# The inverse of each chunk of the delta rule in 32x32 tiles, by halves

## The edit

The chunk's triangle is split into two diagonal blocks of 32 tokens and the block beside them. The diagonal blocks (four to a partition column, at tile positions (0,0), (32,32), (64,64), (96,96)) are inverted as before, one power less; then the block beside the diagonal is computed from the block L of B K^T: LM = L times one half's inverse (`lm`), the other half's inverse transposed (`t0`), and the product of both (`of`). The inverse is put together in `bAt` by ScalarE, whose zero block is cleared once at the start.

```diff
-        lv = [["g1", "N1", "g2", "R1", "S", "P1"], ["n2", "N2", "r2", "R2"], ["j4", "R4", "P2", "n4", "N4"],
-              ["j8", "R8", "P3", "n8", "N8"], ["j16", "R16", "P4", "n16", "N16"], ["p5", "P5", "n32", "N32"],
-              ["p6", "At"]]
+        lv = [["g1", "N1", "g2", "R1", "S", "P1", "L"], ["n2", "N2", "r2", "R2"], ["j4", "R4", "P2", "n4", "N4"],
+              ["j8", "R8", "P3", "n8", "N8"], ["p4", "P4", "n16", "N16"], ["p5", "Ad"], ["lm", "LM", "t0", "T0"]]
...
-        return [[], ["tv", "bw", "X", "tk", "Kt"], [], ["ax", "U"], ["qw", "Qd"], ["su", "O", "ku", "W"], ["qs", "qr", "qq"]]
+        return [["of", "Ao"], ["tv", "bw", "X", "tk", "Kt"], [], ["ax", "U"], ["qw", "Qd"], ["su", "O", "ku", "W"], ["qs", "qr", "qq"]]
...
+def by_block(t, out, lhs, rhs):
+
+    for g in range(8):
+        for q in range(4):
+            h = slice(32 * q, 32 * q + 32)
+            mm = t.matmul(out(g)[h], lhs(g)[h], rhs(g)[h], start=True, stop=True, tile_position=(32 * q, 32 * q),
+                          skip_group_check=True)
+    return mm
+
+
+def of_tokens(t, out, lhs, rhs, pairs):
+
+    for g in range(8):
+        for p in range(2):
+            h = slice(64 * p, 64 * p + 64)
+            for i, j in pairs:
+                mm = t.matmul(out(g)[64 * p + 32 * i:64 * p + 32 * i + 32], lhs(g)[h, 32 * i:32 * i + 32],
+                              rhs(g)[h, 32 * j:32 * j + 32], start=True, stop=True,
+                              tile_position=(64 * p, 64 * p + 32 * i), skip_group_check=True)
+    return mm
...
-            by_head(t, lambda g: b[:, g, :], bf, kf).then_inc(C["b_im"].sem, 1)
+            of_tokens(t, lambda g: b[:, g, 0:32], bf, kf, ((0, 0), (1, 1))).then_inc(C["b_im"].sem, 1)
...
-            by_head(t, lambda g: J1[:, g, :].rearrange("a (i w) -> a i w", i=2), kf, bq).then_inc(C["b_im"].sem, 1)
+            of_tokens(t, lambda g: J1[:, g, 0:32], kf, bf, ((0, 0), (1, 1)))
+            of_tokens(t, lambda g: J1[:, g, 32:64], bf, kf, ((1, 0),))
+            by_head(t, lambda g: J1[:, g, 64:128], kf, qf).then_inc(C["b_im"].sem, 1)
...
-            by_head(t, lambda g: J1[:, g, :], N(1), RP(0)).then_inc(C["b_im"].sem, 1)
+            by_block(t, lambda g: J1[:, g, 0:64], N(1), RP(0)).then_inc(C["b_im"].sem, 1)
...
-        elif kind == "p6":
-            t.wait_ge(C["b_ia"].sem, B_AT["N32", n])
-            t.wait_ge(C["b_iv"].sem, B_AT["P5", n])
-            b = chunk_bank(ev, "b_iv", B_AT["At", n])
-            by_head(t, lambda g: b[:, g, :], N(1), P(0)).then_inc(C["b_im"].sem, 1)
+        elif kind == "lm":
+            t.wait_ge(C["b_ia"].sem, B_AT["Ad", n])
+            b = chunk_bank(ev, "b_ia", B_AT["LM", n])
+            for g in range(8):
+                for p in range(2):
+                    h0, h1 = slice(64 * p, 64 * p + 32), slice(64 * p + 32, 64 * p + 64)
+                    mm = t.matmul(b[h0, g, 0:32], b_L(K)[h1, g, :], b_At(K, n)[h1, g, 32:64], start=True, stop=True,
+                                  tile_position=(64 * p + 32, 64 * p), skip_group_check=True)
+            mm.then_inc(C["b_im"].sem, 1)
...
+        elif kind == "Ad":
+            s_.wait_ge(C["b_im"].sem, B_AT["p5", n])
+            if n < 2:
+                s_.wait_ge(C["b_in"].sem, 1)
+            for q in range(4):
+                h, c = slice(32 * q, 32 * q + 32), 32 * (q % 2)
+                last = s_.copy(b_At(K, n)[h, :, c:c + 32], heads(bank(K, B_BANK["p5", n]))[h, :, 0:32])
+            last.then_inc(C["b_ia"].sem, 1)
+        elif kind in ("LM", "T0"):
+            step, c = {"LM": ("lm", 0), "T0": ("t0", 32)}[kind]
+            s_.wait_ge(C["b_im"].sem, B_AT[step, n])
+            for p in range(2):
+                h = slice(64 * p, 64 * p + 32)
+                last = s_.copy(b_MQ(K)[h, :, c:c + 32], heads(bank(K, B_BANK[step, n]))[h, :, 0:32])
+            last.then_inc(C["b_ia"].sem, 1)
```

More of the change, by code:

```diff
@@ L54, in build_constants @@
         tmt[:, i, :] = np.where(r >= j, (r - j) / (tri0 + r), 0.0).T
-    low = np.tril(np.ones((CC, CC)), -1)
+    low = np.tril(np.ones((CC // 2, CC // 2)), -1)
     two = lambda x: np.concatenate([x, x], axis=0).astype(np.float32)
-    c["LOW"], c["UP"], c["I64"] = two(low), two(low.T), two(np.eye(CC))
+    four = lambda x: two(np.concatenate([x, x], axis=0))
+    c["LOW"], c["UP"], c["I32"], c["I64"] = four(low), four(low.T), four(np.eye(CC // 2)), two(np.eye(CC))
     c["ACOL"], c["WM1"] = two(a_all.T), two(w_all.T - 1.0)
@@ L107 @@
            ("bbbeta", "bbeta"), ("brms", "rmsw"))
-CONST_R = (("c_HALF", "cHALF"), ("c_LOW", "cLOW"), ("c_UP", "cUP"), ("c_I64", "cI64"), ("c_ACOL", "cACOL"),
+CONST_R = (("c_HALF", "cHALF"), ("c_LOW", "cLOW"), ("c_UP", "cUP"), ("c_I32", "cI32"), ("c_I64", "cI64"), ("c_ACOL", "cACOL"),
            ("c_WM1", "cWM1"))
@@ L901 @@
 ATTN_B_PLAN = attn_b_plan()
-B_CHANNEL = {"b_im": ("g1", "g2", "n2", "r2", "j4", "n4", "j8", "n8", "j16", "n16", "p5", "n32", "p6"),
[2 rows of a table removed]
+B_CHANNEL = {"b_im": ("g1", "g2", "n2", "r2", "j4", "n4", "j8", "n8", "p4", "n16", "p5", "lm", "t0", "of"),
[2 rows of a table added]
              "b_rm": ("tv", "bw", "tk", "ax", "qw", "su", "ku"), "b_rv": ("O", "W"), "b_ra": ("X", "Kt", "U", "Qd")}
@@ L929, in b_banks @@
             strip += 1
-        elif ev[0] in ("g1", "n2", "r2", "n4", "n8", "n16", "p5", "n32", "p6", "tv", "tk", "ax", "qt"):
+        elif ev[0] in ("g1", "n2", "r2", "n4", "n8", "p4", "n16", "p5", "lm", "t0", "of", "tv", "tk", "ax", "qt"):
             out[ev] = 2 + chunk % 2
@@ L945, in joint, with over_heads @@
     return a.rearrange("a (g w) -> a g w", w=128)
-def over_heads(a):
-    return a.unsqueeze(1).broadcast_to([128, 8, 64])
+def over_heads(a, w=64):
+    return a.unsqueeze(1).broadcast_to([128, 8, w])
 def b_ring(t, i, n, w):
@@ L982, in b_N, with b_L, b_MQ, b_At @@
 def b_N(K, level):
-    return heads(b_ring(K.bN, level, 2, 512))
+    return heads(b_ring(K.bN, level, 2, 512))[:, :, 0:32]
+def b_L(K):
+    return heads(b_ring(K.bN, 0, 2, 512))[:, :, 32:64]
 def b_RP(K, level):
-    return joint(b_ring(K.bRP, level, 2, 1024))
+    return joint(b_ring(K.bRP, level, 2, 1024))[:, :, 0:64]
+def b_MQ(K):
+    return joint(b_ring(K.bRP, 0, 2, 1024))[:, :, 64:128]
+def b_At(K, n):
+    return heads(b_ring(K.bAt, n, 2, 512))
 def b_st(K, r):
@@ L1106, in attn_b_t @@
         N = lambda level: (lambda g: b_N(K, level)[:, g, :])
-        R = lambda level: (lambda g: b_RP(K, level)[:, g, 0:64])
-        P = lambda level: (lambda g: b_RP(K, level)[:, g, 64:128])
+        R = lambda level: (lambda g: b_RP(K, level)[:, g, 0:32])
+        P = lambda level: (lambda g: b_RP(K, level)[:, g, 32:64])
         RP = lambda level: (lambda g: b_RP(K, level)[:, g, :])
@@ L1180, in attn_b_t @@
             b = chunk_bank(ev, "b_iv", B_AT["N1", n])
-            by_head(t, lambda g: b[:, g, :], bf, kf).then_inc(C["b_im"].sem, 1)
+            of_tokens(t, lambda g: b[:, g, 0:32], bf, kf, ((0, 0), (1, 1))).then_inc(C["b_im"].sem, 1)
         elif kind == "g2":
-            if n > 0:
-                t.wait_ge(C["b_rv"].sem, B_AT["W", n - 2]) if n >= 2 else t.wait_ge(C["b_iv"].sem, B_AT["P4", 0])
-            bq = lambda g: strip[:, g, KB:KQ + 1, tok]
-            by_head(t, lambda g: J1[:, g, :].rearrange("a (i w) -> a i w", i=2), kf, bq).then_inc(C["b_im"].sem, 1)
+            if n == 1:
+                t.wait_ge(C["b_iv"].sem, B_AT["P3", 0])
+            elif n >= 2:
+                t.wait_ge(C["b_rv"].sem, B_AT["W", n - 2])
+            of_tokens(t, lambda g: J1[:, g, 0:32], kf, bf, ((0, 0), (1, 1)))
+            of_tokens(t, lambda g: J1[:, g, 32:64], bf, kf, ((1, 0),))
+            by_head(t, lambda g: J1[:, g, 64:128], kf, qf).then_inc(C["b_im"].sem, 1)
         elif kind == "n2":
@@ L1189, in attn_b_t @@
             b = chunk_bank(ev, "b_ia", B_AT["N2", n])
-            by_head(t, lambda g: b[:, g, :], R(1), N(0)).then_inc(C["b_im"].sem, 1)
+            by_block(t, lambda g: b[:, g, 0:32], R(1), N(0)).then_inc(C["b_im"].sem, 1)
         elif kind == "r2":
@@ L1193, in attn_b_t @@
             b = chunk_bank(ev, "b_ia", B_AT["R2", n])
-            by_head(t, lambda g: b[:, g, :], N(0), R(1)).then_inc(C["b_im"].sem, 1)
+            by_block(t, lambda g: b[:, g, 0:32], N(0), R(1)).then_inc(C["b_im"].sem, 1)
         elif kind == "j4":
@@ L1197, in attn_b_t @@
             t.wait_ge(C["b_iv"].sem, B_AT["P1", n])
-            by_head(t, lambda g: J1[:, g, :], N(1), RP(0)).then_inc(C["b_im"].sem, 1)
+            by_block(t, lambda g: J1[:, g, 0:64], N(1), RP(0)).then_inc(C["b_im"].sem, 1)
         elif kind == "n4":
             b = chunk_bank(ev, "b_ia", B_AT["N4", n])
-            by_head(t, lambda g: b[:, g, :], R(0), N(1)).then_inc(C["b_im"].sem, 1)
+            by_block(t, lambda g: b[:, g, 0:32], R(0), N(1)).then_inc(C["b_im"].sem, 1)
         elif kind == "j8":
@@ L1204, in attn_b_t @@
             t.wait_ge(C["b_iv"].sem, B_AT["P2", n])
```

(104 more changed lines are left out.)

## The program it belongs to

```python
def step(carry, xs):                       # one chunk of 64 tokens, all heads
    W_t, W_avg = carry
    i, Ki, Qi, Vi, Bi = xs
    T = jnp.tril(Bi @ KiT, k=-1)           # 64 x 64, strictly lower
    inv = jnp.linalg.inv(eyeC + T)
    Ui = inv @ (Vi - Bi @ W_t)
    W_new = W_t + KiT @ Ui
    ...
    O_i = Qi @ W_avg * a + Qi @ W_t * c + T_mat * (Qi @ KiT) @ Ui
    return ((W_new, W_avg_new), O_i)
```

## Where the time went without the edit

| | us |
|---|---|
| median of 3 runs | 4333.37 (4295.91 to 4442.82) |
| profiled execution, own time | 4309.87 |
| its span, slowest core | 4308.3 |
| spans of the eight cores | 4272.3 to 4308.3 |
| TensorE busy | 3950.0 (92%) |
| weight loads | 2918.9 (68%) |
| VectorE busy | 2472.0 (57%) |
| ScalarE busy | 1877.9 (44%) |

### Profiler output for the unedited kernel

One profiled execution on the slowest core, in us unless ns is written; L12 is line 12 of the kernel. 1 busy time (PEld: TensorE's weight loads), 2 busy tenths in 40 slices (PEclk: granted clock), 3 DMA queues, 4 the chain that ended last, 5 costly groups with the idle time before them and its releaser, 6 DMA issues.

```text
span 4308.3 us, 94697 instructions; the slowest of 8 cores (4272.3 to 4308.3 us)
## 1 busy us (share of the span) xinstructions
PE 3950.0 (92%) x35036; PEld 2918.9 (68%) x35086; DVE 2472.0 (57%) x4677; ACT 1877.9 (44%) x3136; POOL 450.5 (10%) x838
## 2 busy tenths in 40 slices
PE   5999999999788899799999999999999999678998
PEld 4777667776444455577888888888888888544454
DVE  2345543455599884545454655555455554489884
ACT  1433333333477563434443434334343432277563
POOL 0111111111122110000000000000000000122120
PEclk8999999999899999899999999999999999889999
DMA  6333322233401114211122222222222212321111
GB/s 200 121 88 113 94 93 88 89 110 96 136 25 50 38 48 151 94 64 64 55 75 85 75 100 76 84 77 75 100 76 81 75 63 87 79 82 39 47 44 58
DMA packets 117550, 355.02 MB, mean 82 GB/s; under 512 B 23342, under 2 KB 49096, under 8 KB 104424
## 3 DMA queue, kind: packets, MB, share of 16 engines
q1 hardware_dynamic: 117096, 348.96, 24.6%
HBM read 306.92 MB, written 41.96 MB: 81 GB/s over the span
## 4 chain that ended last, share of the span: by engine, by line
PE 70%; DVE 9%; issue 7%; ACT 6%; DMA 4%; DVEq 2%; SPq 1%; POOL 1%; ACTq 0%; POOLq 0%
PE pair L1075 15%; PE pair L438 14%; PE pair L1141 13%; PE pair L2082 7%; PE pair L469 6%; PE pair L2065 4%; PE pair L1165 4%; DVE bnrm L1452 2%; PE pair L1259 1%; DVE ubuf L2130 1%; DMA xt<-s_x 1%; DVE ubuf L2122 1%; PE pair L454 1%; PE pair L1235 1%; SPq L353 1%
## 5 line engine op out<-in xcount | busy, mean ns | idle before, releaser
L1141 PE MATMUL pair<-blnT,bwk 128*128 128x256 f32 x3072 | 722.1, 389 | 43.9 <-ACT bcnv L1323 35.5
L438 PE MATMUL pair<-alnT,aw 128*128 128x256 f32 x3072 | 722.2, 395 | 0.8 <-ACT alnT L516 0.8
L1141 PEld LDWEIGHTS pair<-blnT,bwk 128*128 128x128 f32 x3072 | 576.8, 192 | 157.3 <-issue 78.1
L438 PEld LDWEIGHTS pair<-alnT,aw 128*128 128x128 f32 x3072 | 600.1, 198 | 118.8 <-issue 34.7
L1442 DVE SCALAR_TENSOR_TENSOR bcnv<-braw,bconv,bcnv 128x256 f32<-128x256 f32 x576 | 279.4, 485 | 476.0 <-ACT bcnv L1323 434.8
L2065 PE MATMUL pair<-xq,w1q 128*128 128x512 bf16 (+2 forms) x2510 | 480.8, 347 | 21.0 <-DVE gbuf L2114 16.3
L2082 PE MATMUL pair<-w2q,qbuf 128*128 128x512 fp8e4 x2048 | 461.9, 380 | 0.0
L2065 PEld LDWEIGHTS pair<-xq,w1q 128*128 128x128 fp8e4 x2560 | 258.7, 101 | 229.3 <-issue 42.0
L2082 PEld LDWEIGHTS pair<-w2q,qbuf 128*128 128x128 bf16 x2048 | 200.7, 98 | 233.8 <-issue 1.3
L1075 PE MATMUL pair<-bRP,bN 64*64 64x64 f32 (+1 forms) x6144 | 295.9, 246 | 7.4 <-ACT bN L1352 6.7
L1075 PEld LDWEIGHTS pair<-bRP,bN 64*64 64x64 f32 x6144 | 271.0, 135 | 25.3 <-issue 25.0
(11 more groups left out here) (227 smaller groups left out, 5279.9 us busy)
## 6 DMA issues: line engine op xcount, KB each, us to landing
bwk<-bWkqv SPq DMA_DIRECT2D x64, 1536.0 KB, 6.3
tin<-fw SPq DMA_DIRECT2D x128, 512.0 KB, 4.2
bwo<-bWout SPq DMA_DIRECT2D x32, 1024.0 KB, 5.5
rbuf<-s_x SPq DMA_DIRECT2D x64, 256.0 KB, 3.1
aw<-aWqkv SPq DMA_DIRECT2D x24, 512.0 KB, 14.7
xt<-s_x SPq DMA_DIRECT2D x20, 512.0 KB
axt<-x_in SPq DMA_DIRECT2D x16, 512.0 KB, 4.8
ares<-x_in SPq DMA_DIRECT2D x32, 256.0 KB, 2.7
```

What stands on the lines that cost most here:

```text
L438: mm = t.matmul(bank(K, b)[:, 0:AW], w[:, m, k, :], a_lnT(K, s)[:, k, :], start=(k == 0), stop=(k == 7))
L1141: mm = t.matmul(b[:, 0:WB], w[:, k, :], lnT[:, k, :], start=(k == 0), stop=(k == 7))
```

## Expected

The prediction took TensorE's time per chunk in the second attention as the bound: 134 us saved there, some 15 us given back for waits, so from 4333 us to 4215 us, range 4040 to 4450.

## On the chip

The kernel now needs 3.6% more time.

The kernel became slower: a median of 4460.44 us of 4 runs (4452.15 to 4723.73) against 4314.64 us before; the ratio of the runs compared is 1.0358, with a 95% interval of 1.0253 to 1.0464. The profiled execution has a span of 4459.9 us; its eight cores lie between 4430.9 and 4459.9 us.

The account below looks back on a forecast made before the run.

Parts of the forecast that it names:

- TensorE sets the pace: Second attention: TensorE busy 386 of 400 us from 2700 to 3100 us, so its own time per chunk decides.
- The price of a small instruction: Chunk inverse on TensorE: 15 ns each for 832 instructions, 13.7 us a chunk; 9 ns if four tiles overlap, even at 20.
- The saving of TensorE's own work in the inverse: Second attention: 4.2 us less TensorE time a chunk than the old 17.9 us, 134 us in all.
- No fixed floor shows down to 35 ns: TensorE matmuls before: 64 columns take 35 ns, 128 take 60 ns, so time follows columns.
- my strongest counter-case: TensorE starts another tile's load and multiply at most every 26 ns: 22.8 us a chunk, about 4490 us; slower by over 2%: 0.28.
- Some 15 us given back for waits: End of a chunk's inverse: the longer run of copies and products in turn costs some 15 us of waits.
- The tail: Diagonal copy, product, copy, product, copy: longer than before; twelve short ScalarE copies, none under 0.21 us, replace three of 0.59 us.

## Review

### Why the prediction was wrong

I forecast 4215 us, faster, and the kernel took 4460.44 us, slower by 3.6%. The main cause is that TensorE's instructions come in blocks of 256 and the 32x32 steps run through a block faster than the next one comes: these stalls are 124.4 us of idle time in the second attention where there were 3.9, and they alone use up nearly all that the smaller products saved (some 129 us by the estimate below). On top of that come a lower granted clock, some 92 us by the same estimate, and longer waits for ScalarE, 57 us more. With the same instructions merely reordered, so that half a projection stands between two small steps, the stalls fell to 66.5 us, the clock came back, and the ratio to the kernel before went from 1.036 to 0.994.

**TensorE sets the pace, so the sum is its time per chunk.** Right at the start, no longer so after: TensorE went from 96% busy in the stretch (1720.4 of 1791.0 us) to 87% (1683.7 of 1929.2).

**The price of a small instruction, 15 ns between 9 and 20.** Right: 12.5 ns for 32 columns, 18.4 ns for 64 (70.5 us / 3840). I put the inverse at 13.7 us a chunk; it is 418.2 us for 30 to 31 chunks, 13.5 to 13.9 us. The saving of TensorE's own work in the inverse, 537 - 418 = some 119 us, is there, and I had forecast 134.

**"No fixed floor shows down to 35 ns", so time follows columns.** Here the reasoning failed. As a price it held (12.5 ns), but it was taken for the whole cost: the rows showed that TensorE keeps up at 35 ns an instruction, and said nothing of whether the instruction stream does when weight load and matmul together take 12.5 ns. It is not a floor under each instruction, as my strongest counter-case had it (26 ns each, 4490 us; the time came near, the mechanism was another): within a burst they start every 12 ns, and then the engine stops, for a median of some 1.3 us, at the border of a block. One such stall fell in the middle of a chain of projection matmuls that waits for nothing, just behind the only transfer of that time, one packet of 16 KB of instructions. Cutting the old 64x64 products into 64x32 ones, nothing else changed, brought 45.1 us of the same stalls, where there were 3.9, and a ratio of 1.024 (part of that is a lower clock).

**Some 15 us given back for waits.** This term of the sum failed: TensorE's idle time grew by 174.9 us. Over the second attention, from the rows: stalls for instructions + 120.5 us, projections behind ScalarE + 31.7, the tail's own waits + 28.4, other waits - 5.7. TensorE's busy time fell by 36.7 us; by an estimate that is 128.7 us less work and 92.0 us more for the clock. Together 138.2 us. The estimate: a projection's matmuls start 216 ns apart at full clock and 427 ns apart at half (medians in the changed kernel), so half of the time that TensorE was busy at half clock, 53.2 us before and 237.1 us after, is counted as lost. The work saved is thus close to the 134 us of the forecast; what ate it was left out.

**The clock was no term at all.** Time at 1.2 GHz in the stretch went from 58.0 us to 276.5 us. TensorE stood idle for 1.8 to 4.8 us ahead of the first eight falls or across them: at three it was a stall for instructions, at three a wait for ScalarE, at two a wait for GpSimd. Over all 58 falls the longest idle time near by was a stall at about 26, a wait for ScalarE at about 25 and another wait at 7. So the stalls are not alone in it. With the small steps in bf16 the stalls went down to 56.1 us while the waits for ScalarE stayed, and 266.2 us at half clock were left; with the steps reordered the stalls went down to 66.5 us and the projections' wait for ScalarE from 59.9 to 25.3 us, and 88.7 us were left. How the 92 us divide between the two isn't shown.

**The tail.** Taken too lightly, though not the main cause: leaving the two products, the transpose and their copies out brought the ratio from 1.036 to 1.002 with all stalls still there (122.6 us), though with 441.8 us of the profile at a granted clock of 0.81, which blurs that ratio. I had counted the short copies at no less than 0.21 us each. A copy of 32 partitions and 256 columns costs 363 ns, hardly less than one of 128 partitions (378 ns), so four pieces cost four times one.

What stays open: why about half of the stalls remained after the reordering. 19 of the 50 gaps (32.8 of 66.3 us) come after 3400 us, where the projections end and little filling is left. TensorE still ran through 43 blocks of 256 in under 3.5 us, and 24 of them ended in a stall; so did 22 of the 111 that took 3.5 to 5 us, and why these did isn't shown. How the lower clock divides between stalls and waits for ScalarE is open too.

### What to carry to other kernels

When a product is cut into smaller tiles, count TensorE's instructions as well as its columns, weight loads and fp32's second pass included: here 66 of the 97 blocks of 256 that were run through in under 3.5 us ended in a stall, and 11 of the 206 longer ones. Alternate dense bursts of small tiles with long matmuls, which was worth 4 points here although cutting the long chains in two cost some 56 us by an estimate; or use a data type that needs one pass where its lower precision will do: bf16 took the stalls at the 32x32 steps from 55.5 to 8.4 us. And price a pause on TensorE, a wait for another engine too, at more than its length: here the granted clock fell 58 times where it had fallen 15 times, for some 92 us.

### What the runs showed of the hardware that was not expected

- Four 32x32 fp32 tiles on the diagonal overlap: 64 matmul and 64 weight-load instructions of 32 columns ran in 0.75 us, 11.7 ns a pair, where 32 pairs of 64x64 tiles took 1.10 us.
- An instruction packet of 16 KB took 0.9 to 1.7 us, and TensorE went on 1.2 to 1.6 us after its end in nearly all stalls; a few of the stalls lasted 4 to 5 us.
- The matmuls of a projection started 216 ns apart at full clock, 263 ns at a granted clock of 0.81 (seen in the run without the tail) and 427 ns at half clock.
- Time at half clock rose almost fivefold (58.0 to 276.5 us) with idle time that rose from 4% to 13% of the stretch.
